# Relational graph layer: one-hots and aggregation matmuls over 8 to 12 nodes a tile, weight calls in one block

## The edit

Tile u of a quad gets its own part of the 20 nodes, (0, 8), (2, 12), (6, 16) or (8, 20), and its one-hot and its matmul cover that part alone, as the pair counts do. The cells and the window cover 80 nodes. The sixteen weight calls stand in one block behind the second quad of the next batch. The edge tables also find out whether every tile lies within its part; if one doesn't, the kernel takes its general path.

```diff
@@ constants
+PARTS = ((0, 8), (2, 12), (6, 16), (8, NEAR))
+WINDOW = 80
-APART0, APART1 = P - NEAR, P - SLICE
+APART0, APART1 = WINDOW - NEAR, P - SLICE
@@ edge_tables, VectorE
+            for u, (lo, hi) in enumerate(PARTS):
+                st.done(dve.memset(past_part[:, u:u + 1], float(NEAR - hi)))
+                st.done(dve.memset(from_part[:, u:u + 1], float(lo)))
...
+            real = within[0:1, 0:TILES].rearrange("p (q u) -> p u q", u=QUAD)
+            st.then(dve.tensor_reduce(least[:], real, AX, ALU.min))
             dve.wait_ge(taken_s, 4)
             st.then(dve.tensor_tensor(near, off_t[:], within, ALU.add))
-            st.then(dve.tensor_reduce(far_q[:], near, AX, ALU.max))
+            st.then(dve.tensor_reduce(far_q[:], near[:, 0:TILES].rearrange("p (q u) -> p u q", u=QUAD), AX, ALU.max))
+            st.then(dve.tensor_tensor(far_q[:], far_q[:], past_part[:], ALU.add))
+            st.then(dve.tensor_reduce(far[:], far_q[:], AX, ALU.max))
...
+            st.then(dve.tensor_tensor(least[:], least[:], from_part[:], ALU.is_ge))
+            st.done(dve.tensor_reduce(fits[:, 10:11], least[:], AX, ALU.min))
@@ gnn0
-        size = H * RELS * (P + NEAR)
+        size = H * RELS * WINDOW
...
-        window_ps = banks[4][:, 0:H * P].rearrange("p (h n) -> p h n", h=H)
+        window_ps = banks[4][:, 0:H * WINDOW].rearrange("p (h n) -> p h n", h=H)
...
+        def part_of(t, cells):
+
+            lo, hi = PARTS[t]
+            return cells.rearrange("p (r n) -> p r n", n=NEAR)[:, :, lo:hi]
+
+        def slots_of(t, cells):
+
+            lo, hi = PARTS[t]
+            return cells.rearrange("p (c n) -> p c n", n=WIDTH)[:, :, lo * CHUNK:hi * CHUNK]
@@ gnn0, ScalarE
-                    act.copy(cells[(m - 1) % 4], zero[:].unsqueeze(2).broadcast_to([P, H * RELS, P + NEAR])
+                    act.copy(cells[(m - 1) % 4], zero[:].unsqueeze(2).broadcast_to([P, H * RELS, WINDOW])
@@ gnn0, TensorE
-            BESIDE = QUADS - H * RELS // (H * QUAD)
+            WEIGHED = QUADS // 2
...
-                return pe.matmul(window_ps[:, h, :], k.wblk[:, h, r, :], cells[m][:, i, 0:P],
+                return pe.matmul(window_ps[:, h, :], k.wblk[:, h, r, :], cells[m][:, i, :],
                                  start=(r == 0), stop=(r == RELS - 1))
...
-            def quad(b, m, n, q, beside):
-                if beside and q == BESIDE:
-                    weigh_ready(b - 1)
+            def quad(b, m, n, q):
...
                     for t in range(QUAD):
-                        ins = pe.matmul(win[q][:, h, :], ring[:, m * BT + q * QUAD + t, h * P:(h + 1) * P],
-                                        onehot[:, (q * QUAD + t) % HELD, :], start=(t == 0), stop=(t == QUAD - 1))
+                        ins = pe.matmul(part_of(t, win[q][:, h, :]), ring[:, m * BT + q * QUAD + t, h * P:(h + 1) * P],
+                                        part_of(t, onehot[:, (q * QUAD + t) % HELD, :]), start=(t == 0),
+                                        stop=(t == QUAD - 1), skip_group_check=True)
                         if h == H - 1 and t == QUAD - 1:
                             ins.then_inc(summed, 1)
-                        if beside and q >= BESIDE:
-                            ins = weigh_one((m - 1) % 4, ((q - BESIDE) * H + h) * QUAD + t)
-                if beside and q == QUADS - 1:
-                    ins.then_inc(done, 1)
...
-                    ins = pe.matmul(banks[7][:, 0:n], low_hot[:, t, :], pair_hot[:, t, 0:n], start=(t == 0),
-                                    stop=(t == QUAD - 1))
+                    ins = pe.matmul(slots_of(t, banks[7][:, 0:n]), low_hot[:, t, :], slots_of(t, pair_hot[:, t, 0:n]),
+                                    start=(t == 0), stop=(t == QUAD - 1), skip_group_check=True)
...
-                        quad(b, m, n, q, window and whole)
+                        quad(b, m, n, q)
...
-                    if window and q == 0 and not whole:
+                    if window and q == (WEIGHED - 1 if whole else 0):
                         weigh(b - 1, (m - 1) % 4)
@@ gnn0, VectorE
-                    ins = dve.tensor_scalar(onehot[:, t % HELD, :], k.cell[:], scal[m][:, OFF_KIND, t:t + 1],
-                                            scal[m][:, WEIGHT_KIND, t:t + 1], ALU.is_equal, ALU.mult)
+                    ins = dve.tensor_scalar(part_of(t % QUAD, onehot[:, t % HELD, :]), part_of(t % QUAD, k.cell[:]),
+                                            scal[m][:, OFF_KIND, t:t + 1], scal[m][:, WEIGHT_KIND, t:t + 1],
+                                            ALU.is_equal, ALU.mult)
...
-                here = k.acc[:, :, cols(base[0] + AHEAD0, P)]
+                here = k.acc[:, :, cols(base[0] + AHEAD0, WINDOW)]
...
-                        ins = dve.tensor_scalar(pair_hot[:, t, i * WIDTH:(i + 1) * WIDTH], k.cell[:, 0:WIDTH],
+                        lo, hi = (CHUNK * n for n in PARTS[t])
+                        ins = dve.tensor_scalar(pair_hot[:, t, i * WIDTH + lo:i * WIDTH + hi], k.cell[:, lo:hi],
```

More of the change, by code:

```diff
@@ L90 @@
 assert H * CELLS <= 512
+assert len(PARTS) == QUAD and set(n for lo, hi in PARTS for n in range(lo, hi)) == set(range(NEAR))
 assert BATCHES % 4 == 1
@@ L278, in edge_tables @@
         size, bound, fits, flags = (a.sb(n, [1, w]) for n, w in
-                                    (("size", HEADS), ("bound", 1), ("fits", 10), ("flags", 3)))
+                                    (("size", HEADS), ("bound", 1), ("fits", 11), ("flags", 3)))
         step, ends = a.sb("step", [P, BATCHES]), a.sb("ends", [1, BATCHES])
@@ L285, in edge_tables @@
         far, apart = a.sb("far", [P, 1]), a.sb("apart", [P, 1])
-        far_q, far_1 = a.sb("far_q", [P, 1]), a.sb("far_1", [P, 1])
+        far_q, far_1 = a.sb("far_q", [P, QUAD]), a.sb("far_1", [P, 1])
+        past_part, from_part = a.sb("past_part", [P, QUAD]), a.sb("from_part", [1, QUAD])
+        least = a.sb("least", [1, QUAD])
         stats, mv = a.sb("xstats", [P, NODE_TILES, 6]), a.sb("xmv", [P, NODE_TILES, 2])
@@ L535, in _ @@
                                           part[rows, :], ALU.add, ALU.add))
-            st.done(dve.tensor_scalar(k.base[:], apart_b[0:1, :, :].rearrange("p b q -> p (b q)"), 0.0, float(P),
+            st.done(dve.tensor_scalar(k.base[:], apart_b[0:1, :, :].rearrange("p b q -> p (b q)"), 0.0, float(APART0),
                                       ALU.max, ALU.min))
+            real = within[0:1, 0:TILES].rearrange("p (q u) -> p u q", u=QUAD)
+            st.then(dve.tensor_reduce(least[:], real, AX, ALU.min))
             dve.wait_ge(taken_s, 4)
             st.then(dve.tensor_tensor(near, off_t[:], within, ALU.add))
-            st.then(dve.tensor_reduce(far_q[:], near, AX, ALU.max))
+            st.then(dve.tensor_reduce(far_q[:], near[:, 0:TILES].rearrange("p (q u) -> p u q", u=QUAD), AX, ALU.max))
+            st.then(dve.tensor_tensor(far_q[:], far_q[:], past_part[:], ALU.add))
+            st.then(dve.tensor_reduce(far[:], far_q[:], AX, ALU.max))
             st.then(dve.tensor_tensor(near[:, START1:TILES], off_t[:, START1:TILES], within1, ALU.add))
@@ L543, in _ @@
             st.then(dve.tensor_scalar(far_1[:], far_1[:], float(P) / SLICE, None, ALU.mult))
-            st.then(dve.scalar_tensor_tensor(far[:], far_q[:], float(P) / NEAR, far_1[:], ALU.mult, ALU.max))
+            st.then(dve.scalar_tensor_tensor(far[:], far[:], float(P) / NEAR, far_1[:], ALU.mult, ALU.max))
             dve.sem_inc(far_made, 1)
@@ L689, in gnn0 @@
         ring, index = k.ring, k.index
-        size = H * RELS * (P + NEAR)
+        size = H * RELS * WINDOW
         flat = [a.sb(f"cells{m}", [P, size])[:] for m in range(2)] + [k.spare[:, m * size:(m + 1) * size]
                                                                      for m in range(2)]
-        cells = [v.rearrange("p (c n) -> p c n", n=P + NEAR) for v in flat]
+        cells = [v.rearrange("p (c n) -> p c n", n=WINDOW) for v in flat]
         rest = k.spare[:, 2 * size:]
@@ L728, in gnn0 @@
         block = ctx.enter_context(nc.Block())
[L730 to L738, removed]
+        g_iota, g_hot = (flat[m][:, 0:RELS * P] for m in range(2))
+        at = H * RELS * P
+        g_agg = k.spare[:, 0:at].rearrange("p (h r n) -> p h r n", h=H, r=RELS)
+        g_cols, g_rows = k.spare[:, at:at + D].rearrange("p (h n) -> p h n", h=H), k.spare[:, at + D:at + 2 * D]
+        assert at + 2 * D <= 2 * size
         g_ps = [banks[i] for i in range(2 * H)]
@@ L1117, in period @@
                     _, bases = nc.values_load_multi_w_load_instructions(
-                        k.base[0:1, cols(b * QUADS, quads)], engines=[dve.engine], min_val=0, max_val=P,
-                        skip_runtime_bounds_check_because="edge_tables clamps every step to 0..P")
+                        k.base[0:1, cols(b * QUADS, quads)], engines=[dve.engine], min_val=0, max_val=APART0,
+                        skip_runtime_bounds_check_because="edge_tables clamps every step to 0..APART0")
```

## The computation

```python
def _L0_gnn_ref(h, weight, edge_src, edge_dst, edge_rel, edge_norm):
    msg = h[edge_src] * edge_norm[:, None]
    seg = edge_rel * N + edge_dst
    agg = jax.ops.segment_sum(msg, seg, num_segments=R * N)
    agg = agg.reshape(R, N, NUM_BASES, SUBMAT_IN)
    W = weight.reshape(R, NUM_BASES, SUBMAT_IN, SUBMAT_OUT)
    out = jnp.einsum('rnbi,rbio->nbo', agg, W)
    return out.reshape(N, NUM_BASES * SUBMAT_OUT)
...
x = x + _L0_gnn_ref(_layernorm(x, axis=-1), L0_gnn_weight, src, dst, edge_type_8, edge_weight)
x = x + _L0_ffn_ref(_layernorm(x, axis=-1)[None], ...)[0]
x = x + _L1_gnn_ref(_layernorm(x, axis=-1), edge_index, L1_gnn_W, L1_gnn_a_src, L1_gnn_a_dst)
x = x + _L1_ffn_ref(_layernorm(x, axis=-1)[None], ...)[0]
```

## The kernel as it stood

| what | value |
|---|---|
| time, median of 3 runs | 4552.85 us (4552.71 to 4553.32) |
| profiled execution, its own time | 4548.73 us |
| span of the profiled execution | 4547.0 us |
| granted TensorE clock, mean over the span | 0.918 |
| TensorE busy | 3575.3 us, 79% |
| VectorE busy | 1872.7 us, 41% |
| ScalarE busy | 1112.2 us, 24% |
| GpSimd busy | 3082.8 us, 68% |
| the relational layer's gathers | 59.06 to 2095.9 us of the span |

### Profiler output for the unedited kernel

One profiled execution on the slowest core, in us unless ns is written; L12 is line 12 of the kernel. 1 busy time (PEld: TensorE's weight loads), 2 busy tenths in 40 slices (PEclk: granted clock), 3 DMA queues, 4 the chain that ended last, 5 costly groups with the idle time before them and its releaser, 6 DMA issues. The chain is left out here.

```text
span 4547.0 us, 69037 instructions
## 1 busy us (share of the span) xinstructions
PE 3575.3 (79%) x21342; PEld 3107.3 (68%) x21342; DVE 1872.7 (41%) x6511; ACT 1112.2 (24%) x2248; POOL 3082.8 (68%) x3233
## 2 busy tenths in 40 slices
PE   1877777777777777776999878888887777787878
PEld 1777777777777777776888666666666666666667
DVE  6645545445454554543766412222222222222222
ACT  3111111111111111112666112222222222222223
POOL 5777777777777777773222477777777777777771
PEclk7988989989898998988999889999899999999999
DMA  6344443434434344444111664444444444444441
GB/s 190 104 117 118 119 118 115 121 115 118 118 115 121 115 117 118 118 118 125 46 53 49 186 197 127 123 129 124 127 124 127 125 127 124 127 124 128 124 128 42
DMA packets 261449, 540.89 MB, mean 119 GB/s; under 512 B 59923, under 2 KB 135119, under 8 KB 261376
## 3 DMA queue, kind: packets, MB, share of 16 engines
q0 software_dynamic: 150672, 417.16, 33.1%
q10 hardware_dynamic: 70936, 75.36, 5.1%
q1 hardware_dynamic: 39768, 47.46, 3.4%
HBM read 480.63 MB, written 59.11 MB: 119 GB/s over the span
## 5 line engine op out<-in xcount | busy, mean ns | idle before, releaser
L765 POOL DMA_INDIRECT ring<-xn,index x1588 | 1507.0, 949 | 492.1 <-issue 472.1
L1936 POOL DMA_INDIRECT ring<-table,index x1516 | 1440.4, 950 | 483.2 <-issue 456.0
L922 PE MATMUL bank<-spare,ring 128*128 128x160 f32 x6448 | 1334.5, 331 | 487.5 <-DMA ring<-xn,index 424.7
L922 PEld LDWEIGHTS bank<-spare,ring 128*128 128x128 f32 x6448 | 1055.9, 213 | 552.4 <-issue 403.1
L2258 PE MATMUL bank<-ring,acc 128*32 128x264 f32 x3032 | 290.0, 522 | 340.7 <-DMA ring<-table,index 339.7
L2037 ACT ACTIVATE ework<-bank,bn 128x256 f32<-128x256 f32 x800 | 407.8, 560 | 560.0 <-PE bank L2280 378.1
L1020 DVE TENSOR_SCALAR spare<-cell,scal 128x160 f32<-128x160 f32 x1612 | 517.8, 382 | 0.1
L2258 PEld LDWEIGHTS bank<-ring,acc 128*32 128x32 f32 x3032 | 138.3, 140 | 457.0 <-issue 436.1
L778 ACT CAST index<-src_of 128x16 int32 (+1 forms) x100 | 20.4, 204 | 1683.8 <-PE bank L905 1665.2
L2280 PE MATMUL bank<-acc,e_w 128*128 (+1 forms) x1600 | 396.1, 394 | 5.2 <-issue 1.8
L2458 DVE TENSOR_TENSOR acc<-cell,off 128x512 f32<-128x512 f32 x102 | 70.6, 692 | 751.2 <-PE bank L2268 728.4
(11 more groups left out here) (330 smaller groups left out, 3523.3 us busy)
## 6 DMA issues: line engine op xcount, KB each, us to landing
ring<-xn,index POOLq DMA_INDIRECT x1612, 2.8
ring<-table,index POOLq DMA_INDIRECT x1516, 2.8
sums<-acc ACTq DMA_DIRECT2D x101, 132.0 KB, 2.3
counts<-panel ACTq DMA_DIRECT2D x72, 140.0 KB
table<-frow SPq DMA_DIRECT2D x24, 264.0 KB, 3.0
nx<-in_x ACTq DMA_DIRECT2D x24, 256.0 KB
x<-nx ACTq DMA_DIRECT2D x24, 256.0 KB, 3.0
fx<-x SPq DMA_DIRECT2D x24, 256.0 KB
```

What stands on the lines that cost most here:

```text
L765: pool.indirect_dma_start(ring[:, m * BT + t, :], None, k.xn_d, bass.IndirectOffsetOnAxis(ap=index[m][:, t:t + 1], axis=0)).then_inc(got[m ...
L922: ins = pe.matmul(win[q][:, h, :], ring[:, m * BT + q * QUAD + t, h * P:(h + 1) * P], onehot[:, (q * QUAD + t) % HELD, :], start=(t == 0), ...
L1936: pool.indirect_dma_start(ring[:, par * BT + t, :], None, k.table1_d, bass.IndirectOffsetOnAxis(ap=index[par][:, t:t + 1], axis=0)).then_i ...
```

## On the chip

| what | before | after |
|---|---|---|
| time, median | 4553.46 us (4548.79 to 4555.70, 10 runs) | 4609.14 us (4589.22 to 4656.89, 8 runs) |
| span of the profiled execution | 4547.0 us | 4601.6 us |
| granted TensorE clock over the span | 0.918 | 0.752 |
| TensorE busy | 3575.3 us, 79% | 4059.5 us, 88% |
| VectorE busy | 1872.7 us | 1740.4 us |

What follows compares the result with a forecast made beforehand. The prediction took GpSimd's gather queue to set the stage's pace, about 20 us per batch of sixteen, with gains only at the ends: -3.5 - 1.0 - 0.8 = -5.3 us, so 4547.6 us, range 4541.5 to 4552.

Steps and rivals of the forecast that it cites:

- general path: A tile outside its 8 to 12 nodes would send the kernel down a far slower path; chance 2 in 100.
- That TensorE only waits in this stage, so that its work costs nothing: In the gather stage TensorE stands 112.5 us in 500 us waiting for rows, so shortening its work returns nothing.
- That half the columns shorten the aggregation calls: Half as many columns in the aggregation matmuls shorten work of an engine that waits anyway, returning nothing over some hundred batches.
- That regrouping the weight calls returns nothing but an earlier first batch: Regrouped weight calls return nothing over the batches; batch 0 is weighed behind quad 1, not quad 3, several microseconds earlier.
- the start stall: GpSimd's one 3.78 us wait at the stage start for ScalarE's index copy; all but 0.3 us should go, -3.5 us.
- The two ends: Stage start and end: -3.5 us from the stall, -1.0 us from a smaller clear, -0.8 us from narrower calls.
- The rival, that the reductions added to the edge tables hold up the start: Reductions outrun VectorE's slack or delay GpSimd's first gathers, some 6 us, about 4555 us; slower by over 0.2% had 0.05.
- the end term: At the stage end, the clear before the last column copy gives about 1.0 us, narrower calls perhaps 0.8 us.

## Looking back

### Why the prediction was wrong

**The main cause.** The kernel became 1.4% slower because the narrower calls let TensorE's granted clock fall from 0.90 to 0.50 through most of the relational layer. At 0.50, which is 1.2 GHz, a call took about 0.217 us whether it had 64, 80 or 96 columns, and the engine could no longer keep up with the gathers: the 96 calls of a batch (counted as in the trace, two for each f32 matmul of the source) are 20.8 us, and the rows of a batch can arrive in 20.0 us. From the first gather to the last the layer took 41.9 us more, and from there to the next layer 10.5 us more. With the aggregation calls alone put back to 160 columns, the clock was 0.91 and the kernel took 4546.66 us, 0.9983 of before, with everything else of the change in place.

**That TensorE only waits in this stage, so that its work costs nothing: the step that failed.** It was true of the kernel before, which waited 112.5 us in 500 us for rows. The prediction held the engine's speed fixed and took the change of its work as the only change. But the reserve that it counted on exists only while the clock stays up. The trace of before had the numbers. The last quad of tiles took 4.01 us for its sixteen calls, 0.25 us each, at a granted clock of 0.60 over those 4 us, where such a quad took 2.34 us at full clock:

```profile
2099.00:2103.00 4.00, 4.00 (x20) 3.96 (x20) 0.00 (x0) 0.00 (x0) 0.00 (x0) 0.60 0.00 0
```

By that, 64 such calls and 32 weight calls of 0.22 us make some 23 us a batch (an estimate), also over 20: at 0.50 the old kernel would not keep pace either. The question to ask was what the change does to the clock.

**That half the columns shorten the aggregation calls.** At full clock they do: sixteen took 1.92 us where they had taken 2.34, in the kernel before with narrow aggregation calls alone. At the low clock 32 narrow calls took 7.05 us, 0.22 us each, more than the 0.146 us of a wide call at full clock, and what the columns saved was lost to the clock. With the narrow aggregation calls alone in the kernel before, TensorE was busy 390 us of 500 and not less than the 382 us of before, at a clock of 0.76.

**That regrouping the weight calls returns nothing but an earlier first batch.** Right for wide calls: the block alone gave 0.9995 (0.9986 to 1.0005), and the start stall of 3.78 us was gone. With narrow calls it matters: the changed kernel with its weight calls spread out again took 4568.58 us (1.0037) at a clock of 0.59. The two narrowings and the block work together, and no single one makes the loss. Narrow aggregation calls alone cost 0.15%, the narrow weight calls and the block without them nothing (0.9983), and the change with weight calls of 128 columns, narrow aggregation calls and block kept, nothing (1.0001, 0.9992 to 1.0011) at a clock of 0.74. Only with all three did the clock stay at 0.50.

**The two ends: -3.5 us for a shorter stall of the gathers at the start, -1.8 us for a smaller clear and narrower calls at the end.** The shorter pieces were there. The four clears went from 2.03 to 1.12 us each, the start stall from 3.78 to 0.70 us, the clear ahead of the last column copy from 2.16 to 1.26 us. In the changed kernel they drown: its last 32 weight calls take 7.08 us, and from the last gather to the next layer it is 36.0 us instead of 25.5. In the kernel with wide aggregation calls, whose clock is 0.91 in the stage, the start gave what was forecast: from the first gather to the last it took 1989.5 us instead of 1992.9. The end gave nothing: from the last gather to the next layer it took 26.7 us instead of 25.5, as its last 32 weight calls took 5.85 us in place of 3.81. Its time is 0.17% below before (0.07 to 0.26%), some 7.7 us, where the prediction had 5.3 us for the whole change; that the two are near is in part luck, as the end term is missing and what makes up the rest was not taken apart.

**The rival, that the reductions added to the edge tables hold up the start.** They cost nothing. VectorE idled 3.27 us before this stage, of 10.19 us before, and the first gather of the stage started 2.4 us earlier. The general path, for a tile outside its part, was not taken: TensorE has 21342 instructions in both kernels.

By the Trainium skill, page "TensorE: Matmul & The Clock Gate", section "LDWEIGHTS (loading the stationary operand)", a weight load takes its columns divided by 1.2 in ns, which makes an estimate of 107 ns for 128 columns. Here f32 loads of that form came every 217 ns at the low clock (6.95 us for 32, changed kernel) and every 114 ns at the full one (3.65 us for 32, kernel before); the measurement decides, and at the low clock it is twice the page's figure. The section "What's actually happening" of the same page names two levels, 1.2 and 2.4 GHz, and the rows agree: stretches stand at 0.50 or 1.00, or at a mean between.

What stays open: why the clock of the changed kernel holds at 0.50 for so long with the block, and alternates without it. That each of the three parts moves it is shown; by what rule is not. Narrow aggregation calls also read and write their columns in runs of 8 to 12 instead of in one piece, and no run separates the runs from the smaller number; for the weight calls, which stay in one piece, the number alone moved it, from 0.50 at 80 columns to 0.74 at 128. That the pace of 0.217 us is that of the weight loads is read from calls of different widths taking the same, and was not tested by itself.

### What to carry to other kernels

Before work is taken from TensorE in a stage where it waits, look at the granted clock and at what its calls cost at the low level, and ask whether the engine would still keep pace there. If not, the spare work may be what holds the clock up: here the same aggregation calls over twice the columns, half of them zeros, took the kernel from 1.0139 to 0.9983 of the time before. And narrower calls save little once a call takes as long as its weight load: 64 or 96 columns, a call took 0.22 us at the low clock.

### What the runs showed that was not expected

TensorE stood at 1.2 GHz while it was busy without a pause. Three stretches of the changed kernel, 40 us each:

```profile
940.00:980.00 40.00, 40.00 (x193) 39.98 (x193) 19.08 (x81) 4.30 (x9) 30.25 (x33) 0.50 0.38 110
...
1980.00:2020.00 40.00, 37.47 (x312) 37.21 (x311) 27.43 (x114) 6.26 (x16) 30.25 (x33) 0.91 0.44 131
...
2060.00:2100.00 40.00, 35.39 (x168) 35.04 (x169) 16.07 (x67) 2.96 (x8) 30.26 (x33) 0.51 0.40 114
```

The engine stood at 0.50 with 40.00 of 40 us busy, came up to 0.91 for 80 us near the end of the stage, working off its backlog with 312 instructions in place of 193, and fell back once it had caught up. The time of the changed kernel also scatters more than that of the kernel before, 4589 to 4657 us against 4549 to 4556 us.
